# Norms of three of four token blocks before the end of two attention stages, with the inverse root on VectorE, and earlier loads of the next stage's inputs

## The diff under test

Transposes of the last node's output for blocks 0, 1 and 2 become jobs (`cell`) in the last node block. Behind them VectorE does the norms, the scale and shift, the add to the stream and the next norm for blocks 0 to 2 in that block, with an inverse root of 19 small VectorE instructions instead of one that asks ScalarE for a square root. For the rotary stage the same is done at place 45 of the first of the four groups of its last block. Only block 3 is left behind each stage. The early normed tiles go to another part of `big`. The two loads of the norm rows and the 21 of the rotary inputs and the MLP inputs are issued in the last node block.

```diff
+CELL_AT = (10, 26, 58)
 class Body:
+        if self.last_of_kind:
+            for k, at in enumerate(CELL_AT):
+                self.jobs[0, at] = ("cell", c, k)
 build_program:
+    TAIL = NBLK - 1
+    early_normed = {2: big[:, 4 * N:4 * N + (NBLK - 1) * BLK]..., 3: big[:, 2 * N:2 * N + (NBLK - 1) * BLK]...}
+    def normed_of(layer, b):
+        return early_normed[layer] if layer in early_normed and b < TAIL else normed_x
 sync:
...
             if isinstance(x, Prep):
                 if kind == "rot":
-                    sp.wait_ge(S["cell_turned"], 4)
-                    load(w_q[:, 0, :], A["wq_w"], "rot_in")
...
...
+                if kind == "nas" and x.last_of_kind and i == 0:
+                    norm_rows()
+                    rotary_and_mlp_inputs()
...
 gpsimd:
-                pool.wait_ge(S["cell_turned"], NBLK)
+                pool.wait_ge(S["cell_turned"], 1)
 scalar, behind the node stage:
-                    for b in range(NBLK):
-                        act.wait_ge(S["cell_turned"], b + 1)
-                        act.activation(tok[block b], ps[:, b, :], ACT.Copy)
+                    act.wait_ge(S["cell_turned"], 1)
+                    act.activation(cell_tokens(TAIL), ps[:, TAIL, :], ACT.Copy)
 scalar, in the body:
+                    if name == "cell":
+                        act.wait_ge(S["job_full"], job + 1)
+                        act.activation(cell_tokens(b), job_bank(job), ACT.Copy)
 tensor, in the body:
+                        if name == "cell":
+                            wait_read(pe, job_named("out", node, b))
+                            turn_cell(b, start_job(job)).then_inc(S["job_full"], 1)
 vector:
+        def inverse_root_alone(eps, t0, t1):
+            v, left, y = (rstd[:, i, t0:t1] for i in range(3))
+            link(dve.tensor_scalar(v, mean_var[:, t0:t1, 1], eps, None, ALU.add))
+            link(dve.tensor_scalar(y.bitcast(I32), v.bitcast(I32), 1, None, ALU.logical_shift_right))
+            link(dve.tensor_scalar(y.bitcast(I32), y.bitcast(I32), -1.0, float(0x5f3759df), ALU.mult, ALU.add))
+            for _ in range(4):
+                link(dve.tensor_tensor(left, y, y, ALU.mult))
+                link(dve.tensor_tensor(left, left, v, ALU.mult))
+                link(dve.tensor_scalar(left, left, -0.5, 1.5, ALU.mult, ALU.add))
+                link(dve.tensor_tensor(y, y, left, ALU.mult))
+        def nodes_normed():
+            dve.wait_ge(S["norm_rows_in"], 32)
+            wait_read(dve, job_named("cell", NODES - 1, 1))
+            norm_in_place(tok, 1e-6, 0, 2 * QT, inverse_root_alone)
+            scale_and_shift(tok, 0, 2 * QT)
+        def nodes_added():
+            wait_read(dve, job_named("cell", NODES - 1, 2))
+            norm_in_place(tok, 1e-6, 2 * QT, QT * TAIL, inverse_root_alone)
+            scale_and_shift(tok, 2 * QT, QT * TAIL)
+            norm_in_place(tok, 1e-5, 0, QT * TAIL, inverse_root_alone)
+            add_to_stream(tok, 0, QT * TAIL)
+            norm_for_turn(2, 0, TAIL, inverse_root_alone)
+        def rotary_added():
+            wait_read(dve, job_named("out", 0, NBLK - 2, kind="rot"))
+            norm_in_place(tok, 1e-5, 0, QT * TAIL, inverse_root_alone)
+            add_to_stream(tok, 0, QT * TAIL)
+            norm_for_turn(3, 0, TAIL, inverse_root_alone)
 vector, behind the node stage:
-                    dve.wait_ge(S["cell_copied"], NBLK)
-                    norm_in_place(tok, 1e-6)
-                    link(dve.tensor_tensor(tok, tok, spread(t_tmp[:, 0:D], TILES), ALU.mult))
-                    link(dve.tensor_tensor(tok, tok, spread(t_tmp[:, D:2 * D], TILES), ALU.add))
-                    norm_in_place(tok, 1e-5)
-                    add_to_stream(tok)
-                    norm_for_turn()
+                    dve.wait_ge(S["cell_copied"], 1)
+                    norm_in_place(tok, 1e-6, QT * TAIL)
+                    scale_and_shift(tok, QT * TAIL, TILES)
+                    norm_in_place(tok, 1e-5, QT * TAIL)
+                    add_to_stream(tok, QT * TAIL)
+                    norm_for_turn(2, TAIL)
 vector, in the body:
+                    if x.last_of_kind and kind == "nas" and (i, p) == (0, OUT_AT["nas"]):
+                        nodes_normed()
+                    if x.last_of_kind and kind == "nas" and (i, p) == (1, FOLD_AT["nas"] + 1):
+                        nodes_added()
+                    if x.last_of_kind and kind == "rot" and (i, p) == (0, OUT_AT["rot"]):
+                        rotary_added()
 vector, behind the rotary stage:
-        norm_in_place(tok, 1e-5, measured=QT * (NBLK - 1))
-        add_to_stream(tok)
-        norm_for_turn()
+        norm_in_place(tok, 1e-5, QT * TAIL)
+        add_to_stream(tok, QT * TAIL)
+        norm_for_turn(3, TAIL)
```

More of the change, by code:

```diff
@@ L23 @@
 F32R = mybir.dt.float32r
+I32 = mybir.dt.int32
 U32 = mybir.dt.uint32
@@ L356, in build_program @@
     normed_x = ob[:, :].rearrange("p (t d) -> p t d", d=D)
+    TAIL = NBLK - 1
+    early_normed = {2: big[:, 4 * N:4 * N + (NBLK - 1) * BLK].rearrange("p (t d) -> p t d", d=D), 3: big[:, 2 * N:2 * N + (NBLK - 1) * BLK].rearrange("p (t d) -> p t d", d=D)}
+    def normed_of(layer, b):
+        return early_normed[layer] if layer in early_normed and b < TAIL else normed_x
     o_part = ob[:, 0:BLK]
@@ L576, in stage_prepared, with norm_rows, rotary_and_mlp_inputs @@
                 stage_keys(kind, 0, (i - 1) * KEYS, (i - 1) * BLK, None if i <= NBLK // 2 else "late_keys_in")
+        def norm_rows():
+            sp.wait_ge(S["parts_ready"], SPLIT[job_named("q2", NODES - 1, NBLK - 1)] + 1)
+            load(t_tmp[:, 0:D], A["ln_g"].rearrange("(a d) -> a d", a=1).partition_broadcast(P), "norm_rows_in")
+            load(t_tmp[:, D:2 * D], A["ln_b"].rearrange("(a d) -> a d", a=1).partition_broadcast(P), "norm_rows_in")
+        def rotary_and_mlp_inputs():
+            load(w_q[:, 0, :], A["wq_w"], "rot_in")
+            load(w_k[:, 0, :], A["wk_w"], "rot_in")
+            load(w_v[:, 0, :], A["wv_w"], "rot_in")
+            load(w_o[:, 0, :], A["wo_w"], "rot_in")
+            for i, name in enumerate(("wq_b", "wk_b")):
+                load(col[:, RB + 2 * i:RB + 2 * i + 1], A[name].rearrange("(p a) -> p a", a=1), "rot_in")
+                load(col[:, RB + 2 * i + 1:RB + 2 * i + 2], A[name + "_swapped"].rearrange("(p a) -> p a", a=1),
+                     "rot_in")
+            load(cos, A["c_cos"], "rot_in")
+            load(sin, A["c_sin"], "rot_in")
+            load(rows[:, 0, :], A["wv_b"].rearrange("(a d) -> a d", a=1).partition_broadcast(P), "rot_rows_in")
+            load(rows[:, 1, :], A["wo_b"].rearrange("(a d) -> a d", a=1).partition_broadcast(P), "rot_rows_in")
+            load(wi, A["wi_T"], "mlp_in")
+            load(wo, A["wo_T"].rearrange("(c p) d -> p c d", p=P), "mlp_in")
+            load(lora_b[0:EXPERTS * RANK, :], A["lora_BT"], "mlp_in")
+            load(gate_a[:, 0:EXPERTS], A["gate_T"], "mlp_in")
+            load(gate_a[:, EXPERTS:GA], A["lora_AT"], "mlp_in")
+            load(gate_bias, A["gate_b"].rearrange("(a d) -> a d", a=1).partition_broadcast(P), "mlp_in")
+            load(rank_row, A["c_rank"].partition_broadcast(P), "mlp_in")
+            load(wo_bias, A["ffn_wo_b"].rearrange("(a d) -> a d", a=1).partition_broadcast(P), "mlp_in")
+            load(col[:, FB:FB + FC], A["wi_b"].rearrange("(c p) -> p c", p=P), "mlp_in",
+                 allow_slow_non_contiguous=True)
         for x in PLAN:
@@ L667, in _ @@
                     send_max_rows(g + 1)
-            if kind == "nas" and x.last_of_kind:
-                load(t_tmp[:, 0:D], A["ln_g"].rearrange("(a d) -> a d", a=1).partition_broadcast(P), "norm_rows_in")
-                load(t_tmp[:, D:2 * D], A["ln_b"].rearrange("(a d) -> a d", a=1).partition_broadcast(P), "norm_rows_in")
         for b in range(NBLK):
@@ L904, in cell_values, with cell_tokens @@
                 .then_inc(S["job_read_act"], 1)
+        def cell_tokens(b):
+            return tok[:, QT * b:QT * (b + 1), :].rearrange("p t d -> p (t d)")
         def acc_copy(g):
@@ L953, in _ @@
                 if kind == "nas":
-                    for b in range(NBLK):
-                        act.wait_ge(S["cell_turned"], b + 1)
-                        act.activation(tok[:, QT * b:QT * (b + 1), :].rearrange("p t d -> p (t d)"), ps[:, b, :],
-                                       ACT.Copy).then_inc(S["cell_copied"], 1)
+                    act.wait_ge(S["cell_turned"], 1)
+                    act.activation(cell_tokens(TAIL), ps[:, TAIL, :], ACT.Copy).then_inc(S["cell_copied"], 1)
                     for _ in range(3):
-                        root()
+                        root(QT * TAIL)
                     copy_turned(2)
@@ L998, in _ @@
                         cell_values(node, b, job)
-        root()
-        root()
+                    if name == "cell":
+                        act.wait_ge(S["job_full"], job + 1)
```

(47 more changed lines are left out.)

## The program it belongs to

```python
x = x + _layernorm(_L0_attn_ref(_layernorm(x)))   # grouped attention
x = x + _layernorm(_L0_ffn_ref(_layernorm(x)))    # 6 nodes, each an attention of 8 heads over all tokens
x = x + _layernorm(_L1_attn_ref(_layernorm(x)))   # rotary attention, 16 heads of 8
x = x + _layernorm(_L1_ffn_ref(_layernorm(x)))    # MLP with 8 experts
# _L0_ffn_ref ends with
out = nodes[NUM_NOD - 1]
return _layernorm(out, ln_g, ln_b)                # eps 1e-6, then the outer norm with eps 1e-5
# node: q, k, v = ew * (nodes[..] @ We + be);  nodes[c] = act_w[c] * mha(q, k, v) @ Wo + q
```

## The kernel as it stood

| | before |
|---|---|
| time, median of 3 runs | 3131.73 us (3130.56 to 3153.36) |
| the profiled execution's own time | 3152.06 us |
| its span | 3150.3 us |
| TensorE busy | 2951.3 us (94%) |
| VectorE busy | 2777.7 us (88%) |
| ScalarE busy | 2370.3 us (75%) |
| VectorE row maxima (L1625) | 4096, 2526.7 us busy |
| granted TensorE clock, mean | 0.946 |

### Profiler output for the unedited kernel

How to read it: one execution, slowest core, us unless ns; L and a number is a source line. 1 busy time by engine, 2 the same in 40 slices (tenths; PEclk the granted TensorE clock), 3 DMA queues, 4 the chain that set the end, 5 groups by cost and what they waited for, 6 DMA issues and landing times.

```text
span 3150.3 us, 51495 instructions
## 1 busy us (share of the span) xinstructions
PE 2951.3 (94%) x19092; PEld 1220.8 (39%) x19092; DVE 2777.7 (88%) x5007; ACT 2370.3 (75%) x4576; POOL 203.3 (6%) x445
## 2 busy tenths in 40 slices
PE   6939999999999999999999999999459999999987
PEld 3524333343333333433333333333124333434324
DVE  5459999999999999999999999998459999999914
ACT  2414888888888888888888888888505888888852
POOL 6300000000000000000000000000000000000000
PEclk8967999999999999999999999999868999999968
DMA  1051322122213221322122221110130100111000
GB/s 23 2 95 24 64 47 49 35 60 42 42 35 64 48 49 31 66 49 49 31 45 55 49 47 27 25 31 14 43 101 17 22 15 21 18 24 17 10 2 14
DMA packets 91089, 118.29 MB, mean 38 GB/s; under 512 B 16563, under 2 KB 50867, under 8 KB 90198
## 3 DMA queue, kind: packets, MB, share of 16 engines
q1 hardware_dynamic: 90838, 114.99, 18.4%
HBM read 82.96 MB, written 31.99 MB: 36 GB/s over the span
## 4 chain that ended last, share of the span: by engine, by line
PE 81%; DVE 13%; DMA 2%; ACT 1%; issue 1%; SPq 1%; POOL 0%; DVEq 0%; POOLq 0%; ACTq 0%
PE ps L1264 29%; PE ps L1248 29%; PE ps L1228 12%; DVE row_max L1625 9%; PE ps L1194 3%; PE ps L1169 1%; DMA parts_k<-big 1%; SPq L487 1%; PE ps L1065 1%; PE ps L1199 1%; ACT big L971 1%; DVE stats L1470 1%; DVE big L1491 1%; PE ps L1215 1%; PE ps L1176 1%
## 5 line engine op out<-in xcount | busy, mean ns | idle before, releaser
L1625 DVE TENSOR_REDUCE row_max<-ps 128x1 f32<-128x512 f32 x4096 | 2526.7, 681 | 101.1 <-PE ps L1228 89.2
L971 ACT ACTIVATE big<-ps 128x512 f32<-128x512 f32 x4096 | 2138.6, 605 | 369.8 <-PE ps L1248 365.6
L1228 PE MATMUL ps<-kst,qst 51*128 51x512 f32 (+1 forms) x4096 | 1467.0, 454 | 60.8 <-DMA kst<-parts_k 60.6
L1248 PE MATMUL ps<-qst,kst 51*128 51x512 f32 (+1 forms) x4096 | 1343.1, 433 | 0.1
L1264 PE MATMUL ps<-big,vst 128*17 128x512 f32 x8192 | 1094.5, 604 | 4.8 <-ACT ob L908 2.1
L1248 PEld LDWEIGHTS ps<-qst,kst 51*128 51x128 f32 (+1 forms) x4096 | 667.4, 186 | 1055.6 <-DVE row_max L1625 552.6
L1228 PEld LDWEIGHTS ps<-kst,qst 51*128 51x128 f32 (+1 forms) x4096 | 685.5, 189 | 243.4 <-ACT big L971 105.1
L1264 PEld LDWEIGHTS ps<-big,vst 128*17 128x17 f32 x8192 | 141.1, 95 | 321.4 <-issue 279.1
L854 ACT ACTIVATE ob<-ps 12x512 f32<-12x512 f32 x64 | 36.6, 571 | 138.0 <-PE ps L1215 138.0
L757 POOL TENSOR_TENSOR parts<-t_tmp,parts 128x512 f32<-128x512 f32 x43 | 55.3, 1286 | 976.2 <-ACT parts L883 976.2
L1644 DVE RECIPROCAL recip<-ps 128x16 f32<-128x16 f32 x64 | 15.8, 247 | 116.1 <-PE ps L1169 116.1
(11 more groups left out here) (187 smaller groups left out, 1094.2 us busy)
## 6 DMA issues: line engine op xcount, KB each, us to landing
qst<-parts_q SPq DMA_DIRECT2D x288, 128.0 KB
kst<-parts_k SPq DMA_DIRECT2D x176, 128.0 KB, 4.7
parts_q<-parts SPq DMA_DIRECT2D x28, 512.0 KB, 2.8
parts_k<-parts SPq DMA_DIRECT2D x20, 512.0 KB, 2.8
qst<-parts_q SPq DMA_DIRECT2D x128, 64.0 KB
parts_k<-big SPq DMA_DIRECT2D x8, 512.0 KB, 7.9
qst<-nothing SPq DMA_DIRECT2D x128, 24.0 KB
qst<-rows_sent SPq DMA_DIRECT2D x128, 24.0 KB
```

Source lines behind the costliest of these rows:

```text
L971: act.activation(probs[:, n % KEPT, :], turn_bank(TURN_OF["score", n]), ACT.Exp, scale=float(dims[kind]) ** -0.5).then_inc(S["exp_done"], 1)
L1228: pe.matmul(turn_bank(TURN_OF["max", j]), qst[rows_at, q0:q0 + P], kst[rows_at, k0:k0 + BLK], start=True, stop=True).then_inc(S["tile_read ...
L1248: pe.matmul(turn_bank(TURN_OF["score", n]), kst[rows_at, k0:k0 + P], qst[rows_at, q0:q0 + BLK], start=True, stop=True).then_inc(S["st_read ...
L1625: dve.tensor_reduce(row_max[:, g % 2, to:to + 1], turn_bank(TURN_OF["max", j]), AX.X, ALU.max) \
```

## A guess before measuring

It took VectorE's chains at the stage ends, and VectorE's maxima with TensorE waiting inside the rotary stage, as the bound. 23 + 12 - 24 = 11 us faster, against 3131.7 about 3121; predicted 3122 us, range 3108 to 3160.

## Timing with the edit

The edit cost 1.8% of the run time.

| | before | after |
|---|---|---|
| median (lowest to highest) | 3142.55 us (3130.56 to 3161.49, 4 runs) | 3201.44 us (3198.53 to 3209.03, 4 runs) |
| ratio, 95% interval | | 1.0177 [1.0137, 1.0217] |
| profiled execution, its span | 3152.06, 3150.3 us | 3209.03, 3207.2 us |
| TensorE busy | 2951.3 us | 3019.0 us |
| VectorE busy | 2777.7 us | 2800.9 us |

The change makes the kernel slower by 1.8%. The times of before lie in two groups, near 3131 us with a mean granted clock near 0.954 and from 3149 us up with one near 0.945, and the profiled execution is of the upper one; that the clock falls in the rotary tail in one group and not in the other is inferred, as no profile shows the lower group. All runs after lie within 11 us, at 0.922 to 0.925.

What follows compares the result with a forecast made beforehand.

Steps and rivals of the forecast that it cites:

- The node end: End of the node stage, where everything waits for one VectorE chain: 39.4 us down to 15.8, net gain 23 us.
- the early work that was to hide in the tail: Node stage: early work falls where VectorE has no maxima left and hides; ScalarE gets three 0.6 us copies in its tail.
- The rotary end: End of the rotary stage: 25.7 us shrink to about 14 with one block left, gain 12 us.
- The length of the pause: Rotary group 0, 123 maxima to come: two norms and the add take VectorE 22.4 us, and TensorE stands too.
- starts again at half clock: 2 us more: TensorE behind the rotary stall: restarting at half clock adds 2 us, for a cost of 24 us there.
- strongest way to the other side: Rotary stage: granted clock stays at 0.50 after the stall, about 3235 us; slower by over 1% had chance 0.20.
- 1.3 us for a tile with maxima at half clock: Rotary maxima behind the stall, in the half-clock case: 123 tiles at about 1.3 instead of 0.6 us.
- 0.86 us: Rotary tail in the half-clock case: 88 tiles at 0.86 (27 us / 32 exponentials) instead of 0.5 us.

Runs made afterwards that it cites:

- the node part alone: The change without its early rotary work, the rotary stage normed behind its end as in the kernel before: 3130.58 us median of 10 runs, ratio 0.9937.

## Review

### Why the prediction was wrong

The prediction was 3122 us, 11 us faster than before, in a range of 3108 to 3160; the kernel takes 3201.44 us and is 1.8% slower (ratio 1.0177 [1.0137, 1.0217]).

**The main cause of the outcome** is that the norm of the rotary stage was put where VectorE still had 123 row maxima to find. TensorE stood for 21.96 us, its granted clock fell from 1.00 to 0.50 (from 2.4 to 1.2 GHz), and it stayed there to the end of the stage, though TensorE was busy for 121.49 of the next 122 us. With six products of 128 by 128 weights and 512 columns added behind the pause to bring the clock back, and the same pause of 21.96 us, the kernel took 3151.14 us in the median and 3125.76 at the lowest, against 3201.44 and 3198.53. The pause cost 22 us of its own length and the lost clock some 81, worked out below.

**The node end, forecast as a gain of 23 us, gave 17.** The stretch that was to shrink did shrink, from 46 to 23 us. But the early work that was to hide in the tail did not hide in full: its second part took VectorE 30.4 us, and the scaling of the last block's heads began 5.3 us later than before; the prediction had checked that no maxima were left, not that the work was done in time. With the node part alone the kernel took 3130.58 us, ratio 0.9937 [0.9897, 0.9977].

**The rotary end, forecast as a gain of 12 us, gave 10.4** (25.7 to 15.3 us, where about 14 were forecast). The missing 1.4 us are the half clock again, in the output job: in the run with the added products, where TensorE reached this end at full clock, the same stretch took 14.0 us (3047.70 to 3061.65).

**The length of the pause** that the rotary work makes in the wrong place was seen and well sized: 22.4 us forecast, a pause of 21.96 us measured. With that work moved to where no maxima are left the kernel took 3120.12 us, ratio 0.9899 [0.984, 0.9958].

**The step that failed** is "starts again at half clock: 2 us more". It did start at half clock, but did not leave it for the rest of the stage. The profile of before had the sign twice. In its rotary tail the clock stood at 0.50 with TensorE busy 27.00 of 27 us. And at the start of the rotary stage, behind the idle time between the stages, it stood at 0.50 for 45.58 us with TensorE busy for 45.52 on maximum products over 35 rows. There the kernel before already issues four products whose results nobody reads (`keep_busy`, eight recorded passes of 128 by 128 weights and 512 columns), and behind them the clock was 1.00. Windows of the profile before, with the busy time of PE, PEld, DVE, ACT and POOL, then the clock:

```profile
2343.35:2388.93 45.58, 45.52 (x84) 22.19 (x84) 44.72 (x76) 1.87 (x2) 0.87 (x4) 0.50 0.08 18
2388.93:2394.50 5.57, 5.57 (x9) 2.23 (x8) 3.41 (x6) 0.00 (x0) 0.00 (x0) 0.64 0.11 18
2394.50:2450.00 55.50, 55.42 (x357) 22.17 (x358) 54.53 (x92) 46.45 (x90) 0.87 (x4) 1.00 0.07 13
```

The prediction named the clock that stays at half as its strongest way to the other side and gave it, with everything else that is slower, a chance of 0.20. All four runs lie within 11 us at a mean clock of 0.922 to 0.925, as the profiled one, so it was the rule here and not the exception. In the profiled one the maxima behind the pause took 44.8 us more than before, and the last 88 tiles 84.3 us, where with the node part alone they took 48.3 at full clock (2967.76 to 3016.05). So the clock cost some 45 + 36 = 81 us against a run that keeps it; the added products bear that out, with 73 us between the lowest runs and 6.9 us of their own, 80 in all. The price of that case, 3235 us, was too high: it took 1.3 us for a tile with maxima at half clock, and (3039.39 - 2918.51) / 123 = 0.98 us were measured. For a tile of the tail it took 0.86 us, where its own division, 27 us by 32, gives 0.84 and 84.3 / 88 = 0.96 were measured.

The Trainium skill, "TensorE: Matmul & The Clock Gate", section "Part 1: The HAM clock gate", says that the throttled clock is the default and activity releases it. The fall behind a pause agrees with it here (1.00 to 0.50 in the 22 us). The release does not: a TensorE that the profile shows as busy for 204.02 of 205 us stayed at 0.50, and the measurement decides.

Left open: why the clock falls in the tail of some runs and not of others. Four profiles reach the tail at full clock. All have a pause of 1.05 or 1.06 us there, where TensorE waits for a copy of ScalarE. In two (before, and the rotary work moved to the tail) the clock fell soon behind it, at 3007 and 2988 us; in two (the node part alone, and the added products) it stayed. Of before and of the node part alone:

```profile
3005.57 1.05 PE L1264 MATMUL ps<-big,vst 128*17 128x512 f32 x8 [1.06 <-ACT ob L908]
...
2983.53 1.05 PE L1291 MATMUL ps<-big,vst 128*17 128x512 f32 x8 [1.05 <-ACT ob L928]
```

Also open is why small products hold the full clock once they have it but did not regain it here, while with the rotary work in seven pieces it came back at 2961 us for a few microseconds and again at 3063. Which property of the added products brings it back (the size of their weights, their 512 columns, or that they come one behind the other) is not shown.

### What to carry to other kernels

Work moved ahead of a barrier is free only where its engine has nothing left that others wait for: count the tiles still to come at that place, and then the time to the next duty, not the busy share. Where TensorE runs dense small products in lockstep with another engine, a pause costs not only its length but possibly the full clock for the rest of the stage; cutting the work into pieces of 2 to 4 us did not save it (3188.16 us, ratio 1.0118 [1.0087, 1.0149]). If a pause can't be avoided, a few products of 128 by 128 weights and 512 columns behind it can bring the clock back: 6.87 us of them took 50 us off the median.

### What the runs showed of the hardware

- Behind one pause of TensorE of 2.66 us, in a stream at clock 1.00, the clock fell to 0.50. Behind a pause of 1.05 us it fell in two profiles and stayed in two.
- At half clock, products over 35 rows and value products with 17 columns kept TensorE busy 121.49 of 122 us and did not bring the full clock back; twelve recorded passes of 128 by 128 weights and 512 columns (6.87 us) did, and the same small products then held it for 125 us. The kernel before shows the same at the start of its rotary stage: 45.52 of 45.58 us busy at 0.50, then eight such passes, then 1.00.
- The inverse root of 19 dependent VectorE instructions on 12 values a partition took 3.9 us (2898.47 to 2902.39), 0.21 us an instruction, of which the profile shows 0.17 as busy.
